# Top-k attention heads on one core: scores recomputed by keys, the cut applied by TensorE, the mask made by GpSimd, two heads' corrections in one chain

### What is the reference?

```python
topk = max(1, int(s * SPARSITY))          # int(1024 * 0.1) = 102
scores = jnp.einsum('bhqd,bhkd->bhqk', q, k) * scale
scores = jnp.where(causal, scores, minv)
kth = jax.lax.top_k(scores, topk)[0][..., -1:]
sparse = jnp.where(scores >= kth, scores, minv)
probs = jax.nn.softmax(sparse, axis=-1)
out = jnp.einsum('bhqk,bhkd->bhqd', probs, v)
```

### What does the change do?

The kept scores are no longer read back from SBUF for the softmax. TensorE computes them again with keys on the partitions; the row maximum is subtracted inside that product by three more rows of the operands, which hold the negated maximum in three bf16 parts (GpSimd splits it, TensorE and ScalarE lay it out as rows). GpSimd writes a mask `cut` of the scores under `kth` for all eight tiles, and TensorE adds -1e30 times that mask to the recomputed scores; ScalarE then takes the exponential straight from PSUM into what the value product reads. The transposes of exponentials, the copies after them and VectorE's multiplication by the comparison are gone.

For the eight largest below the guess, TensorE also computes the scores a third time by rows and adds -3e38 times the mark `above`, so VectorE takes the maxima from PSUM and its pass that made `rest` is gone. GpSimd corrects round 1 of one head and round 3 of the next in one chain of twice the width, so a step has three chains in place of four. The seven picks of `kth` become three instructions. The order on GpSimd in a step is now: correction 0, guess, split of maxima, correction 2, mask, corrections 1 and 3. `slots_of` is `slots` with the end of the loop as an argument; the loads go by heads in place of pairs.

```diff
+    KM = QK_ROWS + 3
+    SCT, PT = 3, 4
...
+        qa = st.sb("qa", [QK_ROWS, 2, S], BF16)
+        ka = st.sb("ka", [QK_ROWS, 2, S], BF16)
+        qb = st.sb("qb", [KM, 2, S], BF16)
+        kb = st.sb("kb", [KM, 2, S], BF16)
+        v = st.sb("v", [P, 2, TB * VW])
         scores = st.sb("scores", [P, 4, OFF[TB]])
-        e = st.sb("e", [P, OFF[TB]])
-        pt = st.sb("pt", [P, 4, 512])
-        o = st.sb("o", [VH, 2 * PAIRS, S])
-        rest = st.sb("rest", [P, 2, S])
+        cut = st.sb("cut", [P, 2, OFF[TB]], BF16)
...
+        sct = st.ps("sct", [P, SCT, 512])
+        ov = st.ps("ov", [P, 2, 2, P])
...
+                fills += [("rest", s - 3, 0), ("rest", s - 3, 1), ("bad", s - 3)]
+                fills += [("rest", s - 3, i) for i in range(2, BUSY)]
...
+        groups = [[(0, 0, 4)], [(1, 1, 3), (3, 3, 1)]]
+        groups += [[(k, 4, 4)] for k in range(5)]
+        groups += [[(5, 5, 3), (7, 7, 1)], [(2, 2, 2), (6, 6, 2)]]
+        NCH = len(groups)
...
-                def transposes(i):
-                    pe.wait_ge(e_cut, at(lambda s: (s - 4) * TB + i + 1))
-                    for j in chunks_of[i]:
-                        t, k0, nb = chunks[j]
-                        pe.wait_ge(tp_free, at(lambda s: ONE + (s - 4) * NCH + j))
-                        for m in range(nb):
-                            k = OFF[t] + (k0 + m) * P
-                            last = nc.tensor.transpose(tp[:, j % 2, m * P:(m + 1) * P], e[:, k:k + P], core.ident[:])
-                        last.then_inc(tp_full, 1)
...
+                        if more:
+                            last = nc.tensor.matmul(sc[:, n % 2, lo:hi], gone[:], above[:, OFF[t] - P + lo:OFF[t] - P + hi],
                                                     start=False, stop=True)
...
+                def rest(i):
+                    h2, t = (s - 3) % 2, i + 1
+                    if i == 0:
+                        pe.wait_ge(qb_in[h2], at(lambda s: ((s - 3) // 2 + 1) * 12 * 16))
+                    pe.wait_ge(sc_free, at(lambda s: ONE + place["rest", s - 3, i]))
+                    pe.wait_ge(above_full, at(lambda s: (s - 3) * BUSY + i + 1))
+                    score_matmuls(place["rest", s - 3, i], qb[0:QK_ROWS, h2], kb[0:QK_ROWS, h2], t, True).then_inc(sc_full, 1)
...
+                def rows(k):
+                    n = sct_place["rows", s - 3, k]
+                    if k == 0:
+                        pe.wait_ge(mpart_full, at(lambda s: s - 2))
+                    pe.wait_ge(sct_done, at(lambda s: ONE + sct_place["rows", s - 3, k]))
+                    for i, t in enumerate(row_tiles[k]):
+                        last = nc.tensor.matmul(sct[96:128, n % SCT, i * P:(i + 1) * P], mpart[:, (s - 3) % 2, t, :],
+                                                core.ident_bf[:], start=True, stop=True)
+                    last.then_inc(sct_full, 1)
...
+                def transposed(j):
+                    h2, n = (s - 4) % 2, sct_place["chunk", s - 4, j]
+                    if j == 0:
+                        pe.wait_ge(cut_full, at(lambda s: (s - 3) * TB))
+                    pe.wait_ge(sct_done, at(lambda s: ONE + sct_place["chunk", s - 4, j]))
+                    col = 0
+                    for k, t0, m in groups[j]:
+                        nc.tensor.matmul(sct[:, n % SCT, col:col + m * P], kb[:, h2, k * P:(k + 1) * P],
+                                         qb[:, h2, t0 * P:(t0 + m) * P], start=col == 0, stop=False)
+                        col += m * P
+                    for i, (k, t) in enumerate(blocks[j]):
+                        block_out = sct[:, n % SCT, i * P:(i + 1) * P]
+                        if k == t:
+                            nc.tensor.matmul(block_out, core.ident_bf[:], core.below[:], start=False, stop=False)
+                        last = nc.tensor.matmul(block_out, cut[:, h2, OFF[t] + k * P:OFF[t] + (k + 1) * P], drop[:],
+                                                start=False, stop=i == 3)
+                    last.then_inc(sct_full, 1)
...
+                if live(s - 3):
+                    for k in range(3):
+                        rows(k)
+                for j in range(NCH):
+                    if live(s - 4):
+                        transposed(j)
+                        if j >= 2:
+                            values(j - 2)
+                    if live(s - 3) and j == 5:
+                        rest(0)
+                        rest(1)
+                if live(s - 4):
+                    values(NCH - 2)
+                    values(NCH - 1)
+                if live(s - 3):
+                    count_bad()
+                    for i in range(2, BUSY):
+                        rest(i)
...
-                def exponentials(i):
-                    t = order[i]
-                    if i == 0:
-                        act.wait_ge(nmax_full, at(lambda s: s - 2))
-                    if s > 3:
-                        act.wait_ge(tp_full, at(lambda s: ONE + (s - 4) * NCH + chunks_of[i][-1] + 1))
-                    nc.scalar.activation(e[:, OFF[t]:OFF[t + 1]], scores[:, (s - 3) % 4, OFF[t]:OFF[t + 1]],
-                                         ACT.Exp, bias=nmax[:, (s - 3) % 4, t:t + 1]).then_inc(e_full, 1)
...
+                def exponentials(j):
+                    n = sct_place["chunk", s - 4, j]
...
+                    nc.scalar.activation(pt[:, ((s - 4) * NCH + j) % PT, :], sct[:, n % SCT, :], ACT.Exp).then_inc(sct_done, 1)
...
                 run(counts(0, s - 1, lambda s: s - 1))
+                if live(s - 3):
+                    for k in range(3):
+                        rows(k)
                 c2 = counts(2, s - 2, lambda s: s - 2)
                 for j in range(NCH):
                     if live(s - 4):
-                        copy(j)
+                        exponentials(j)
                     run(c2[j * BUSY // NCH:(j + 1) * BUSY // NCH])
                 c1 = counts(1, s - 1, lambda s: s - 1)
-                run(c1[:1])
+                run(c1[:2])
                 if live(s - 4):
-                    half_out(1)
-                    half_out(0)
-                run(c1[1:])
-                for i in range(TB):
-                    if live(s - 3):
-                        exponentials(i)
+                    heads_out()
+                run(c1[2:])
...
+                def correct(*parts):
+                    parts = [(r, h, head) for r, h, head in parts if live(h)]
+                    if not parts:
                         return
-                    h4 = h % 4
-                    now, br = at_now[:, h4], bracket[:, h4]
-                    pool.wait_ge(counted[r], at(lambda s: head(s) + 1))
-                    g.tensor_tensor(now[:, 1, :], signed[:, h4, :], minus_half[:], ALU.mult)
+                    N = len(parts)
+                    rings = sorted(h % 4 for r, h, head in parts)
+                    ring = slice(rings[0], rings[-1] + 1, max(1, rings[-1] - rings[0]))
+                    now, br = at_now[:, ring], bracket[:, ring].rearrange("p h a b t -> p h a (b t)")
+                    at, over = now[:, :, 0, :], now[:, :, 1, :]
+                    sd, df = side[:, 0:N], diff[:, 0:N]
+                    gp, far_off, by = gap[:, 0:N], moved[:, 0, 0:N], moved[:, 1, 0:N]
+                    for r, h, head in parts:
+                        pool.wait_ge(counted[r], at_step(lambda s, head=head: head(s) + 1))
+                    g.tensor_tensor(over, signed[:, ring], minus_half[:, 0:N], ALU.mult)
...
+                def split_maxima():
+                    cols = [mpart[:, s % 2, :, i] for i in range(3)]
+                    if live(s - 4):
+                        pool.wait_ge(sct_full, at(lambda s: sct_place["rows", s - 4, 2] + 1))
+                    g.tensor_tensor(nmax[:], largest[:, (s - 2) % 4, :], minus_one[:, 0, :], ALU.mult)
+                    pool.drain()
+                    g.tensor_copy(cols[0], nmax[:])
+                    pool.drain()
+                    g.tensor_tensor(nmax[:], nmax[:], cols[0], ALU.subtract)
+                    pool.drain()
+                    g.tensor_copy(cols[1], nmax[:])
+                    pool.drain()
+                    g.tensor_tensor(cols[2], nmax[:], cols[1], ALU.subtract).then_inc(mpart_full, 1)
+                def cuts():
+                    h4, h2 = (s - 3) % 4, (s - 3) % 2
+                    pool.wait_ge(kth_full, at(lambda s: s - 2))
+                    pool.sem_inc(pool_turn, 1)
+                    for t in range(TB):
+                        g.tensor_scalar(cut[:, h2, OFF[t]:OFF[t + 1]], scores[:, h4, OFF[t]:OFF[t + 1]], kth[:, h2, t:t + 1],
+                                        None, ALU.is_lt).then_inc(cut_full, 1)
+                correct((0, s - 1, lambda s: s - 1))
+                if live(s):
+                    guess()
+                if live(s - 2):
+                    split_maxima()
+                correct((2, s - 2, lambda s: s - 2))
+                if live(s - 3):
```

(86 more changed lines are left out.)

287 lines of the change are left out of this document (152 added, 135 removed).

### Where does the old version spend its time?

How to read it: one execution, slowest core, us unless ns; L and a number is a source line. 1 busy time by engine, 2 the same in 40 slices (tenths; PEclk the granted TensorE clock), 3 DMA queues, 4 the chain that set the end, 5 groups by cost and what they waited for, 6 DMA issues and landing times. The chain is left out here.

```text
span 8397.4 us, 115627 instructions
## 1 busy us (share of the span) xinstructions
PE 6082.6 (72%) x31800; PEld 3588.5 (43%) x31800; DVE 5216.6 (62%) x12000; ACT 3980.0 (47%) x7572; POOL 1916.7 (23%) x5152
## 2 busy tenths in 40 slices
PE   6799967799889967996844445544554554679978
PEld 3366646466534433444521333333333333334445
DVE  4423258432467736772286888888888887367821
ACT  1021122212136603662202888888888887036622
POOL 0000000000000000000002777777777775000000
PEclk9899988899889958998976666776776666589989
DMA  0000000000143325442012000000000000254420
GB/s 26 28 1 0 0 4 0 28 0 0 54 104 70 61 64 127 72 70 56 9 50 68 13 18 12 18 18 12 18 13 18 18 13 5 56 135 70 71 57 20
DMA packets 219752, 310.92 MB, mean 37 GB/s; under 512 B 37283, under 2 KB 124966, under 8 KB 219110
## 3 DMA queue, kind: packets, MB, share of 16 engines
q1 hardware_dynamic: 219142, 304.50, 15.6%
HBM read 196.23 MB, written 106.95 MB: 36 GB/s over the span
## 5 line engine op out<-in xcount | busy, mean ns | idle before, releaser
L1863 ACT ACTIVATE attn_b_heads_signs<-attn_b_heads_scores,attn_b_heads_at_now 128x256 bf16<-128x256 f32 (+6 forms) x1792 | 1463.7, 817 | 191.9 <-POOLq L1977 134.0
L1797 PE MATMUL attn_b_heads_sc<-attn_b_heads_ks,attn_b_heads_qs 96*128 96x512 bf16 (+3 forms) x768 | 319.2, 498 | 1139.0 <-DVE attn_b_heads_scores L2017 1105.3
L1481 ACT ACTIVATE ffn_heads_pt<-ffn_heads_sct 128x1024 f32<-128x1024 f32 (+3 forms) x768 | 588.3, 810 | 354.4 <-PE ffn_heads_sct L1412 271.2
L1827 PE MATMUL attn_b_heads_ov<-attn_b_heads_pt,attn_b_heads_v 128*17 128x128 f32 x4608 | 633.9, 289 | 62.1 <-ACT attn_b_heads_pt L1884 61.6
L1534 DVE TENSOR_REDUCE ffn_heads_nmax<-ffn_heads_sc 128x1 f32<-128x512 f32 (+1 forms) x896 | 586.0, 688 | 148.1 <-PE ffn_heads_sc L1386 80.9
L1797 PEld LDWEIGHTS attn_b_heads_sc<-attn_b_heads_ks,attn_b_heads_qs 96*128 96x128 bf16 x768 | 59.6, 108 | 1274.7 <-DVE attn_b_heads_scores L2017 1228.1
L1383 PE MATMUL ffn_heads_sc<-ffn_heads_ks,ffn_heads_qs 96*128 96x512 bf16 (+3 forms) x1536 | 483.9, 344 | 72.8 <-DMA ffn_heads_v<-v_rows 57.6
L1827 PEld LDWEIGHTS attn_b_heads_ov<-attn_b_heads_pt,attn_b_heads_v 128*17 128x17 f32 x4608 | 433.1, 102 | 214.8 <-issue 78.4
L1884 ACT ACTIVATE attn_b_heads_pt<-attn_b_heads_tp 128x512 f32<-128x512 f32 (+3 forms) x768 | 356.8, 486 | 221.3 <-PE attn_b_heads_tp L1811 220.7
L516 PE MATMUL ffn_dn<-ffn_w2e,ffn_he 128*128 128x256 f32 x2048 | 461.5, 384 | 0.0
L1811 PE MATMUL attn_b_heads_tp<-ident,attn_b_heads_e 128*128 128x128 f32 x2304 | 414.0, 320 | 56.9 <-DVE attn_b_heads_e L2112 56.9
(11 more groups left out here) (368 smaller groups left out, 13134.3 us busy)
## 6 DMA issues: line engine op xcount, KB each, us to landing
qk<-ffn_qkv_part SPq DMA_DIRECT2D x96, 256.0 KB, 2.2
ffn_heads_qs<-qk SPq DMA_DIRECT2D x192, 128.0 KB, 4.3
ffn_heads_ks<-qk SPq DMA_DIRECT2D x192, 128.0 KB, 6.5
v_rows<-ffn_qkv_vt SPq DMA_DIRECT2D x8, 2048.0 KB, 8.0
ffn_heads_v<-v_rows SPq DMA_DIRECT2D x32, 512.0 KB, 8.6
qk<-attn_a_qkv_part SPq DMA_DIRECT2D x48, 256.0 KB, 2.2
attn_a_heads_qs<-qk SPq DMA_DIRECT2D x96, 128.0 KB, 4.2
attn_a_heads_ks<-qk SPq DMA_DIRECT2D x96, 128.0 KB, 6.4
```

The lines of the kernel that those rows point to most:

```text
L1481: nc.scalar.activation(pt[:, j % PT, 2 * p:2 * p + 2, 0:nb * P], sct[:, p, :, 0:nb * P], ACT.Exp).then_inc(pt_full, 1)
L1797: last = nc.tensor.matmul(sc[:, n % 2, lo:hi], qs[:, s % 4, t * P:(t + 1) * P], ks[:, s % 4, lo:hi], start=True, stop=not has)
L1827: last = nc.tensor.matmul(ov[:, half, (t % 4) * P:(t % 4 + 1) * P], v[:, h // 2 % PAIRS, h % 2, kb * VW:kb * VW + VH], pt[:, j % 4, m * P: ...
L1863: last = nc.scalar.activation(signs[:, OFF[t] - P:OFF[t + 1] - P], scores[:, h % 4, OFF[t]:OFF[t + 1]], ACT.Sign, bias=at_now[:, h % 4, 0, ...
```

### How long did it take before?

| what | from the page |
|---|---|
| time, three runs | 8399.66, 8406.57, 8395.7 us |
| the profiled execution | 8399.28 us, its span 8397.4 us |
| busy over the span | PE 72%, DVE 62%, ACT 47%, POOL 23% |

### Faster or slower?

The kernel now needs 2.6% more time.

The changed kernel takes 8622.51 us (median of 4 runs) against 8400.86 us before: the ratio is 1.0264, with a 95% interval of 1.0246 to 1.0282. That is 222 us more, or 3.5 us for each of the 64 heads: averaged over the stage, a head's step went from 39.9 to 43.3 us.

A forecast was written before the change was run, and what follows sets the result against it. GpSimd was taken to set the step; its work falls to 34 to 36 us, but a new ring through VectorE ends last at about 37 us a head, 1.9 us less, 120 us over 64 heads: 8280 us, between 8110 and 8460.

The forecast's parts named there:

- the price of the mask: On GpSimd, writing 4608 mask elements at the iota's 0.96 ns, with eight starts, takes about 6 us a head.
- GpSimd's sum: GpSimd's own work per head after the change, with savings and additions counted, comes to some 34 to 36 us.
- the doubled power instruction: On GpSimd, the second half of the power instruction in the double-width chain adds about 1.4 us a head.
- The split of the maxima: On GpSimd, splitting the row maxima into parts adds about 2 us a head.
- the 1.85 us of waiting: In the kernel before, GpSimd waited 1.85 us of the 38.8 us a head takes from one nmax to the next.
- The stretching: VectorE's passes with two SBUF operands lengthen GpSimd's guess and chains; removing them saves GpSimd perhaps 3 us a head.
- The new ring through VectorE: kth on VectorE, mask, double chain, next marks on VectorE, maxima waiting for TensorE: ends last at about 37 us a head.
- GpSimd alone set the step before: In the kernel before, GpSimd, not VectorE, sets the step: 38.8 us a head, of which it waited 1.85 us.
- The rival that was named: Mask at twice its price, or TensorE late with the maxima: 41 us a head, 8540 us; chance of slower 0.26.
- The other half of that rival: TensorE, making every score three times at a clock of 0.6 to 0.7, delivers maxima late: 41 us a head, 8540 us.

### Why was the prediction wrong?

The main cause, outright: the change puts the mask of the scores under kth (`cuts` in the diff) on GpSimd, which has no time left, and there the mask takes 13.6 us a head, not the 6 us that were forecast. With the mask moved to VectorE and everything else of the change kept, the kernel took 8123.3 us, where the kernel before took 8397.2 us in the same rounds; with the mask on GpSimd it took 8622.5 us, against 8400.9 us. So the rest of the change, with the mask's 3.5 us on VectorE, gains 274 us, and the mask's place costs 499.

**The step that failed is the price of the mask.** The prediction priced 4608 elements at 0.96 ns, from an index generator (iota) of 1024 elements that took GpSimd 980 ns, and added eight starts. An instruction that only writes is no measure for one that reads a tile, computes with a scalar and writes. Run alone, with VectorE idle, the mask's instruction took GpSimd 2.84 us for 1024 elements, 2.5 ns each beyond a start of 0.3 us, where a plain copy took 1.04 us. Put into the prediction's own sum of 34 to 36 us, 13.6 us in place of 6 make 42 to 44 us; the step was 43.3 us. The nearest row would have been the price of a GpSimd instruction of the same operation; the kernel before had that operation only on 7 elements, where the start hides the slope, and the prediction took the wrong neighbour in place of a wide range.

A line of the Trainium skill points to the same error: its page "GPSIMD Engine Reference", section "4.1 Engine selection", says of GpSimd that "1-input is roughly line-rate". The trace agrees for the copy (1.04 us for 1024 elements) and not for the mask's instruction (2.84 us); the measurement decides.

**The rest of GpSimd's sum was nearly right.** Forecast were a chain of 7.5 to 9 us and 3 us of stretching less, and 1.4 us more for the doubled power instruction, so chains shorter by 9.1 to 10.6 us; the four chains went from 34.8 to 23.3 us, 11.5 us less, with 1.1 us more for that instruction in them. The split of the maxima was forecast at 2 us and took 1.6. The forecast sum for GpSimd was 34 to 36 us a head; with a mask made 5.7 us long by narrowing it, GpSimd waited for no engine and the kernel took 8121.9 us, (8400.9 - 8121.9) / 64 = 4.4 us a head less than before, about 35 us. That the two meet is in part luck: the 1.85 us of waiting that the prediction took off its 38.8 us lie before the head that it timed, and 38.8 us is one head, where the mean step was 39.9 us. With the whole mask 7.9 us more a head, 506 us over 64 heads, make 8628 us; 8622.5 were measured.

**The stretching was real.** The prediction held that VectorE's passes with two SBUF operands lengthen GpSimd's chains. The correction of round 2 took 9.4 us with those passes and 7.1 us after they were gone, that of round 0 8.2 and 7.5 us. In the kernel before, with one of the two passes left away and GpSimd's program untouched, the four chains took 30.1 us a head in place of 33.4 (first start to last end, mean of 44 heads). The Trainium skill's page "SBUF — State Buffer", section "Who interferes with whom", has GpSimd share ports with VectorE's instructions of two SBUF inputs and with some of its faster modes. The trace agrees: the mask's instruction took 2.84 us alone, 2.96, 3.19 and 2.84 us beside VectorE's two-input passes, and 3.76 and 3.56 us beside one-input passes over f32 in SBUF, the quickest of which took 0.69 us for 1024 elements.

**The new ring through VectorE was not the limit.** It was forecast to end last at 37 us a head, and this term was wrong too, the other way: with the mask narrowed to 5.7 us, nearly its forecast price, the kernel took 8121.9 us and not 8280. In the changed kernel VectorE waited 10.4 us a head for the mask and 5.0 us for the last guess, and GpSimd for no engine, so GpSimd's own work set the step. With the mask cut to one column the kernel took 8110.7 us: below some 6 us of mask another limit ends last, at about 35 us a head, and a shorter mask goes no further. There GpSimd waited 3.6 us a head for ScalarE's counts and ScalarE 3.7 us for GpSimd's corrections; that a ring of these two sets the step is argued, not shown.

**That GpSimd alone set the step before was too simple.** The prediction read that from a GpSimd that hardly waited. Without VectorE's pass over the marked scores the kernel before took 8325.3 us: VectorE lost 5.8 us a head, GpSimd's chains 3.3 us, and the step only 1.1 us. In that run GpSimd waited 94.8 us over 26 heads for ScalarE's counts (8.1 us before), and ScalarE 4.4 us for GpSimd (44.5 us before): ScalarE, with the transposes that it waits for, was full next, about 1 us a head behind GpSimd. With two corrections in one chain, and nothing else, the kernel before took 8420.2 us, 0.3% more: correction 1 then waits for the third count, 9.2 us a head of waiting in place of the chain saved. With both edits it took 8359.9 us. With ScalarE's copies narrowed too it took 8356.5 us, but there ScalarE waited longer for the transposes by nearly what the copies lost, so that run does not tell what a shorter ScalarE would give. What holds the kernel before once its chains are joined stays open.

**The rival that was named came true.** "Slower if the mask takes twice my price" had 41 us a head and 8540 us; the mask took 2.3 times the price, and the kernel 8622.5 us. It got its place in the text, but too small a chance: the price hung on one row of another instruction. The other half of that rival, TensorE late with the maxima, did not happen: VectorE stood idle 0.5 us a head for TensorE before the third of its seven maxima, and on average no longer than that before any other.

### What carries over to other kernels?

Before work is moved to an engine that is already full, price it there by a row of the same operation, operands and length on that engine; where the trace has none, run that instruction once by itself, or let the range hold the price at two or three times the neighbour's. Of a change in many parts, try each part's place for itself: here the same mask on VectorE, which the rest of the change had relieved, turns 2.6% slower into 3.3% faster (8123.3 us). An engine that hardly waits can have another right behind it: with GpSimd's chains 3.3 us a head shorter, the old kernel's step fell by only 1.1 us, and GpSimd then waited for ScalarE.

### What did the runs show of the hardware?

- GpSimd: an instruction with one operation of a tile with a scalar (comparison, subtraction, addition; constant or one per partition; f32 or bf16) took 2.8 us for 128x1024; adding a tile of that size to itself took 1.89 us and copying it 1.04 us. That a tile with a scalar is slower than an addition of two tile operands was not expected; both operands were the same tile here, so the price for two different ones is not shown.
- VectorE did the same comparison from f32 to bf16 in 0.75 us for 128x1024, where VectorE's comparison that also counts, in the kernel before, took 1.28 us.
- GpSimd's power instruction took 1.51 us on 7 elements and 2.62 us on 14: most of its price goes with the elements, so a chain of double width saves starts but little of this.
- Contention goes both ways: beside GpSimd's comparisons three of VectorE's six two-input passes over 1024 elements took 1.23 us and three 1.98 to 1.99 us; of its six one-input passes three took 0.69 us and three 1.36 to 1.44 us.
